# Softmax denominators of a fused attention and displacement kernel: copy and reciprocal at other steps, the last pair's without memory

## The edit

For pairs 0 to 4 the copy of the denominators moves to step 2 of the next pair (it was step 3 for pairs 0 to 3) and the reciprocal moves from step 2 to step 3, behind `add_up` and one `kv_stats` unit. In step 6 `k_scales` changes places with a `kv_stats` unit, in step 7 of the last pair `o_second` with the statistics of the next input. For pair 5 VectorE takes the reciprocal of all of `D_BANK` (128 x 512) from PSUM, TensorE spreads the four rows over the partitions with a matmul against ones into banks 6 and 7 (`r_spread`), ScalarE copies the pair's output from PSUM to `r_t` meanwhile, and VectorE multiplies the two; the transfers for this pair are gone. TensorE's order in `phase_c` changes: units 4 and 5, whose banks the spread uses, come behind.

```diff
@@ sync @@
-                d_rows(b, NP - 1)
-                r_write(b, NP - 1)
                 if with_next:
-                    stats_write(sp, "x", b + 1)
-                r_broadcast(b, NP - 1, later)
-                if with_next:
-                    stats_read(sp, "x", b + 1)
+                    stats_to_groups(sp, "x", b + 1)
@@ scalar @@
+            def o_evict_last(b):
+                act.wait_ge(s_pv, (b + 1) * (NT // 2))
+                act.wait_ge(s_olo, b * NP + NP - 1)
+                k = o_bank[(NP - 1) % 2]
+                nc.scalar.activation(r_t.rearrange("p (a n) -> p a n", a=2), ps[:, k:k + 2, :], ACT.Copy).then_inc(s_oev, 1)
...
-                        if p and m == (3 if p <= 4 else 2):
+                        if p and m == 2:
                             d_copy(b, p - 1, later)
...
             def span_end(b, later):
-                d_copy(b, NP - 1, later)
+                o_evict_last(b)
@@ vector @@
+            def d_reciprocal_last(b):
+                dve.wait_ge(s_d, b * NP + NP)
+                dve.wait_ge(s_dt, (b + 1) * NR * 64)
+                nc.vector.reciprocal(d_sb[:, :], ps[:, D_BANK, :]).then_inc(s_rlast, 1)
+
+            def o_normalise_last(b):
+                dve.wait_ge(s_oev, b + 1)
+                dve.wait_ge(s_rps, b + 1)
+                r2 = r_t.rearrange("p (a n) -> p a n", a=2)
+                nc.vector.tensor_tensor(r2, ps[:, D_BANK:D_BANK + 2, :], r2, ALU.mult).then_inc(s_on, 1)
...
-                        if m == 2:
+                        if m == 3:
+                            if p <= 4:
+                                kv_stats(b, nxt)
                             if p:
                                 d_reciprocal(b, p - 1)
-                            if p <= 4:
-                                kv_stats(b, nxt)
-                        if m == 3:
                             if p <= 4:
                                 kv_stats(b, nxt + 1)
                                 variances(b, p + 1)
...
                         if m == 6:
                             if p <= 3:
+                                k_scales(b, p + 1)
                                 kv_stats(b, nxt + 3)
-                                k_scales(b, p + 1)
...
                         if m == 7 and p:
+                            o_second(b, p - 1)
                             if p == NP - 1 and with_next:
-                                x_stats(b + 1, (0, 1))
-                            o_second(b, p - 1)
+                                x_stats(b + 1, range(3))
...
             def group_end(b, with_next):
                 if with_next:
-                    x_stats(b + 1, (2, 3))
-                d_reciprocal(b, NP - 1)
+                    x_stats(b + 1, (3,))
+                d_reciprocal_last(b)
                 if with_next:
-                    x_stats(b + 1, (4, 5))
+                    x_stats(b + 1, (4,))
+                o_normalise_last(b)
+                if with_next:
+                    x_stats(b + 1, (5,))
                     channel_aggregate("x", b + 1)
-                o_normalise(b, NP - 1)
+                o_second(b, NP - 1)
                 if with_next:
                     group_var(dve, "x", b + 1)
-                o_second(b, NP - 1)
-                if with_next:
                     group_spread_x(dve, b + 1, H_UP)
@@ tensor @@
+            def r_spread(b):
+                pe.wait_ge(s_rlast, b + 1)
+                for j in (0, 1):
+                    for s in (0, 1):
+                        row = 32 * (2 * s + j)
+                        last = nc.tensor.matmul(ps[s * HD:(s + 1) * HD, D_BANK + j, :], ones[row:row + 1, 0:HD],
+                                                d_sb[row:row + 1, :], start=True, stop=True)
+                last.then_inc(s_rps, 1)
+
             def phase_c(b):
                 pe.wait_ge(s_on, b * NP + NP - 1)
-                for u in range(2, 6):
-                    if u == 5:
-                        pe.wait_ge(s_dsb, b * NP + NP)
-                    project(b, u, range(CT - 2))
+                project(b, 2, range(CT - 2))
+                project(b, 3, range(2))
+                r_spread(b)
+                project(b, 3, range(2, CT - 2))
                 pe.wait_ge(s_olo, b * NP + NP - 1)
-                for u in range(6):
+                for u in range(4):
                     project(b, u, [CT - 2])
+                pe.wait_ge(s_on, b * NP + NP)
+                for u in (4, 5):
+                    project(b, u, range(CT - 1))
                 pe.wait_ge(s_olo, b * NP + NP)
                 for u in range(6):
                     project(b, u, [CT - 1])
```

More of the change, by code:

```diff
@@ L47, in gn_attention_displace @@
     NP = NH // 2
+    NR = NP - 1
     G = 32
@@ L247, in gn_attention_displace @@
         s_r = sem("s_r")
+        s_rlast = sem("s_rlast")
+        s_rps = sem("s_rps")
+        s_oev = sem("s_oev")
         s_on = sem("s_on")
@@ L403, in d_rows @@
             def d_rows(b, p):
-                sp.wait_ge(s_dsb, b * NP + p + 1)
+                sp.wait_ge(s_dsb, b * NR + p + 1)
                 for g in range(4):
@@ L409, in r_write @@
             def r_write(b, p):
-                sp.wait_ge(s_rt, b * NP + p + 1)
+                sp.wait_ge(s_rt, b * NR + p + 1)
                 sp.dma_start(r_rows.rearrange("s (a n) -> (s a) n", n=2 * N // P), dt_sb[:, :]).then_inc(s_rrow, 16)
             def r_broadcast(b, p, later):
-                sp.wait_ge(s_rrow, (b * NP + p) * 16 + 16)
+                sp.wait_ge(s_rrow, (b * NR + p) * 16 + 16)
                 if later or p:
@@ L611, in d_copy @@
                 act.wait_ge(s_d, b * NP + p + 1)
-                if later or p:
-                    act.wait_ge(s_dt, (b * NP + p) * 64)
+                if p:
+                    act.wait_ge(s_dt, (b * NR + p) * 64)
+                elif later:
+                    act.wait_ge(s_rps, b)
                 nc.scalar.activation(d_sb[:, :], ps[:, D_BANK, :], ACT.Copy).then_inc(s_dsb, 1)
@@ L807, in d_reciprocal @@
             def d_reciprocal(b, p):
-                dve.wait_ge(s_dt, (b * NP + p) * 64 + 64)
+                dve.wait_ge(s_dt, (b * NR + p) * 64 + 64)
                 nc.vector.reciprocal(dt_sb[:, :], dt_sb[:, :]).then_inc(s_rt, 1)
+            def d_reciprocal_last(b):
[7 more added lines that the diff above has]
+                nc.vector.tensor_tensor(r2, ps[:, D_BANK:D_BANK + 2, :], r2, ALU.mult).then_inc(s_on, 1)
             def o_normalise(b, p):
-                dve.wait_ge(s_r, (b * NP + p) * 32 + 32)
+                dve.wait_ge(s_r, (b * NR + p) * 32 + 32)
                 r2 = r_t.rearrange("p (a n) -> p a n", a=2)
@@ L1140, in weigh @@
                 if m >= MD[p]:
-                    if m == MD[p] and (later or p):
-                        pe.wait_ge(s_dsb, b * NP + p)
+                    if m == MD[p] and p:
+                        pe.wait_ge(s_dsb, b * NR + p)
+                    if m == MD[p] and p == 0 and later:
+                        pe.wait_ge(s_rlast, b)
                     last = denominators([ring_of(p, s, m) for s in (0, 1)], m == MD[p], False)
```

## What the kernel has to compute

```python
def attention(xn, W_qkv, W_proj, b_proj):       # xn: group norm of x
    q, k, v = heads(tokens(xn) @ W_qkv.T)       # 12 heads of 64, N = 1024 tokens
    scores = var(v) @ var(k).T * hd ** -0.5     # variances over the 64 channels of a head
    attn = softmax(scores, axis=-1)             # exp / sum: the denominators
    return image((attn @ v) @ W_proj.T + b_proj)

x = x + attention(gn(x), W_qkv, W_proj, b_proj)
x = x + displace(gn(x), offset)                 # shift of each channel, then a separable 3 x 3 blur
```

## The kernel as it stood

| what | value |
|---|---|
| median of 3 runs | 2263.07 us (2258.71 to 2267.14) |
| profiled execution, its own time | 2257.91 us |
| its span in the profile | 2256.3 us |
| TensorE matmul busy | 2036.6 us, 90% |
| VectorE busy | 1676.5 us, 74% |
| ScalarE busy | 1179.1 us, 52% |
| granted TensorE clock, whole span | 0.956 |
| granted clock, 1080 to 1096 us (a group's end) | 1.00 |
| granted clock, 1096 to 1108 us (behind it) | 0.72 |
| VectorE waiting at the 48 reciprocals | 174.4 us, longest 10.0 |
| TensorE reaches `phase_c` of one group | 1081.51 us |

### Profiler output for the unedited kernel

One profiled execution on the slowest core, in us unless ns is written; L12 is line 12 of the kernel. 1 busy time (PEld: TensorE's weight loads), 2 busy tenths in 40 slices (PEclk: granted clock), 3 DMA queues, 4 the chain that ended last, 5 costly groups with the idle time before them and its releaser, 6 DMA issues.

```text
span 2256.3 us, 36312 instructions
## 1 busy us (share of the span) xinstructions
PE 2036.6 (90%) x13036; PEld 1118.5 (50%) x13036; DVE 1676.5 (74%) x3695; ACT 1179.1 (52%) x1285; POOL 192.3 (9%) x215
## 2 busy tenths in 40 slices
PE   3899999998999999999899989999899999999970
PEld 2665346552655436563375625655265543665330
DVE  7676566986678865887668976698668886688837
ACT  5466525664266742667336752566426674265701
POOL 2000000110001100110000100011000110011001
PEclk7999999999999999999999999999999999999995
DMA  6311302334023521335113350233412342133304
GB/s 241 132 49 58 95 11 95 114 115 131 11 100 118 160 68 39 104 110 173 30 53 118 114 161 11 95 114 120 126 31 84 120 163 57 39 119 118 104 20 168
DMA packets 106989, 219.14 MB, mean 97 GB/s; under 512 B 53024, under 2 KB 53792, under 8 KB 106784
## 3 DMA queue, kind: packets, MB, share of 16 engines
q1 hardware_dynamic: 74816, 100.12, 15.1%
q0 software_dynamic: 25920, 94.38, 11.4%
q10 hardware_dynamic: 6048, 22.02, 2.9%
HBM read 158.28 MB, written 57.80 MB: 96 GB/s over the span
## 4 chain that ended last, share of the span: by engine, by line
PE 37%; DVE 27%; DMA 13%; ACT 10%; issue 8%; SPq 3%; POOL 1%; DVEq 0%; ACTq 0%; POOLq 0%
PE ps L1150 13%; PE ps L1135 12%; DVE bt L805 10%; PE ps L1096 9%; ACT ring L607 8%; DVE st L754 6%; DMA a_sb<-a_rows 3%; DMA dt_sb<-d_sb 3%; PE ps L1117 3%; SPq L407 3%; DMA bt<-r_rows 2%; DMA a_rows<-at 2%; DVE bt L849 2%; DVE bt L846 1%; DVE bst_x L728 1%
## 5 line engine op out<-in xcount | busy, mean ns | idle before, releaser
L607 ACT ACTIVATE ring<-a_sb,coef 128x1024 f32<-128x1024 f32 x768 | 810.7, 1136 | 48.5 <-DMA a_sb<-a_rows 33.1
L1096 PE MATMUL ps<-wkv_hi,h_sp 128*128 128x256 f16 x4608 | 786.8, 276 | 11.8 <-DVE h_sp L745 9.9
L1135 PE MATMUL ps<-ring,xv 128*64 128x512 f32 x3072 | 704.0, 606 | 1.4
L1096 PE MATMUL ps<-wkv_lo,h_sp 128*128 128x256 f16 x2304 | 634.7, 275 | 0.0
L1096 PEld LDWEIGHTS ps<-wkv_hi,h_sp 128*128 128x128 f16 x4608 | 455.5, 99 | 103.4 <-issue 31.8
L805 DVE TENSOR_TENSOR bt<-bt,ring 128x1024 f32<-128x1024 f32 x416 | 487.7, 1212 | 1.4 <-ACT ring L607 1.4
L1135 PEld LDWEIGHTS ps<-ring,xv 128*64 128x64 f32 x3072 | 210.0, 139 | 421.3 <-issue 386.5
L591 ACT ACTIVATE xv<-ps 128x256 f32<-128x256 f32 x192 | 73.5, 383 | 653.2 <-DVE st L754 653.2
L1150 PE MATMUL ps<-xv,wp_hi 128*128 128x512 f16 x1152 | 358.9, 389 | 41.0 <-DVE xv L820 28.3
L754 DVE BATCH_NORM_STATS2 st<-ps 128x6 f32<-128x64 f32 x1536 | 216.5, 209 | 57.8 <-PE ps L1096 56.9
L1096 PEld LDWEIGHTS ps<-wkv_lo,h_sp 128*128 128x128 f16 x2304 | 227.8, 99 | 28.1
(11 more groups left out here) (122 smaller groups left out, 1341.3 us busy)
## 6 DMA issues: line engine op xcount, KB each, us to landing
a_sb<-a_rows SPq DMA_DIRECT2D x96, 512.0 KB, 4.8
xv<-in_x POOLq DMA_DIRECT2D x48, 512.0 KB, 3.7
bt<-r_rows SPq DMA_DIRECT2D x96, 256.0 KB, 3.9
h_sp<-in_x ACTq DMA_DIRECT2D x42, 512.0 KB, 4.1
shift_rows<-bt POOLq DMA_DIRECT2D x42, 512.0 KB, 2.9
out<-xv POOLq DMA_DIRECT2D x42, 512.0 KB, 2.9
shift_rows<-ring SPq DMA_DIRECT2D x12, 528.0 KB, 14.0
xv<-in_L_conv_W_qkv SPq DMA_DIRECT2D x4, 1152.0 KB, 8.9
```

What stands on the lines that cost most here:

```text
L607: nc.scalar.activation(ring_of(p, s, m), a_sb[:, h % 4, :], ACT.Exp, scale=coef[:, h, m:m + 1]).then_inc(s_exp, 1)
L1096: last = nc.tensor.matmul(ps[:, kv_bank[u % 2], half * 2 * P:(half + 1) * 2 * P], h_sp[:, k, hp, m * P:(m + 1) * P], wkv[wpart][:, k, q * ...
L1135: last = nc.tensor.matmul(ps[s * HD:(s + 1) * HD, o_bank[p % 2] + j, :], v_sb[:, p, m, s * HD:(s + 1) * HD], ring_of(p, s, m)[:, j * HALF: ...
```

## Timing with the edit

New time over old: 0.9701, so faster.

| | before | after |
|---|---|---|
| median of the runs | 2261.9 us (4 runs) | 2195.25 us (4 runs, 2189.54 to 2199.01) |
| ratio, 95% interval | | 0.9701 [0.9671, 0.9731] |
| profiled execution, own time | 2257.91 us | 2193.13 us |
| span | 2256.3 us | 2191.6 us |
| granted TensorE clock | 0.956 | 0.975 |

The account below looks back on a forecast made before the run. The prediction took TensorE to bound the kernel, busy 2036.6 of 2256.3 us. Gains of 45 us inside groups and 32 us at eight group ends sum to 77 us, so 2186 us, between 2163 and 2222.

Parts of the forecast that it names:

- TensorE bounds the kernel, and the change shortens the two chains that it waits for: Whole kernel: TensorE busy 2036.6 of 2256.3 us; its largest waits, 58.7 us for `kmx` and 28.3 for last `o_sp`, shorten.
- The wait at the reciprocal goes, by copy and reciprocal together: Inside a group: VectorE's 3.29 us wait at every pair's reciprocal goes, and `kmx` comes about 2.7 us sooner.
- 45 of the 58.7 us vanish: all waits under 2.7 us, and the 4.2 us ones shrink to 1.5: Inside a group, TensorE's waits for `kmx`: those under 2.7 us vanish, the longest shrinks from 4.2 to 1.5; 45 us gained.
- At the group's end 6.7 us go for 4 us net, 32 us for eight groups: Group end: a 4.49 us stall and some 2.2 us of lowered clock go, less spread and reciprocal wait; net 4 us.
- The reciprocal of 512 columns takes about 3.2 us: Last pair, VectorE: about 3.2 us at 5.9 ns an element, from 253 ns at 16 and 164 ns at one.
- The spread takes 1.8 us: Group end, TensorE: four spreading matmuls take 1.8 us, by the rate of 7.09 us for sixteen.
- Under 1 us is lost waiting for it: Group end: the reciprocal, from 1081.8, ends near 1085, where TensorE reaches the spread; under 1 us lost.
- The statistics of the next input stay off the path: Group end: the next input's statistics end later, but skip the queue behind the broadcast and stay off the path.
- The strongest way to a slower kernel, a reciprocal of over 12 us: Group end: reciprocal over 12 us holds the spread ahead of ready matmuls; extra 11 us a group, about 2275 us; slower 0.02.

## Afterwards

### Why the forecast of the time was right, and which of its terms were off

The main cause of the measured gain is that VectorE's reciprocals of pairs 0 to 4 no longer stand ahead of ready work. Before, VectorE, which runs its instructions in program order, stood at these 40 reciprocals for 136.1 us until the rows of the denominators had landed (at all 48 for 174.4 us). The statistics behind them, which TensorE needs for the transposition of `kmx`, came late with it. With the reciprocal behind one more addition and a statistics unit the wait fell to 18.5 us in 15 of the 40. The moves inside a group alone took the kernel to 2213.05 us (ratio 0.9769, 52 us gained); the last pair's new path alone to 2243.51 us (0.9903, 22 us); both together to 2195.25 us against 2261.9 (0.9701, 67 us).

Of the moves inside a group the reciprocal's is shown to matter by itself: put back alone, it costs 20 us (2214.95 us). The copy put back alone costs nothing (2197.7 us), nor does `k_scales` (2192.46 us). But the moves stand in for each other in part. With the reciprocal at its old step, the earlier copy, the later first statistics unit and `k_scales` still give 28.6 us together (2214.95 us, against 2243.51 with all four at their old places). No run takes these three apart.

The forecast was 2186 us, 77 us gained, as 45 inside a group and 32 at the groups' ends. The first part was worth 52 and the second 22, each alone; their sum of 74 us is 7 more than the 67 measured together, which is within the intervals. So the time was met in part because two errors of opposite sign partly cancelled. Point by point:

- *TensorE bounds the kernel, and the change shortens the two chains that it waits for*: right for both chains. Its waits for `kmx` fell from 58.7 to 20.9 us, those for the last pair's output from 28.3 us to none. But "bounds" was too strong for the kernel before: of the chain of work that ended last TensorE had 37% and VectorE 27%, and after the change 69% and 11%.
- *The wait at the reciprocal goes, by copy and reciprocal together*: right in the outcome, but the late reciprocal does it without the early copy. With the copy alone put back the kernel took 2197.7 us (ratio 0.9697), the same. With the reciprocal alone put back it took 2214.95 us (0.9788), and VectorE stood 3.0 us at each on average in spite of the early copy: in the pair whose timeline was read, the copy comes behind exponentials that wait, through an eviction, for VectorE's own statistics.
- *45 of the 58.7 us vanish: all waits under 2.7 us, and the 4.2 us ones shrink to 1.5*: the step that was mis-sized in its parts. TensorE's seven waits of about 3 us stand in pair 0, where no reciprocal is taken at all, and 20.9 us of them stayed. The waits of about 4.15 us in pair 4 went wholly: in the group that was read `kmx` is now ready 1.2 us before TensorE comes for it, so against TensorE it comes over 5 us sooner, and not 2.7. VectorE now waits for TensorE's projections instead (80.7 us at its statistics in all, against 56.9). So 37.8 us went, 28.8 of them in pair 4 of seven groups. A term was left out that made good for it: behind one 4.15 us stall sixteen records took 4.96 us at a granted clock of 0.76, and 3.65 us at 1.00 after. With the moves alone the matmuls' busy time fell by 15.2 us (known to several us only) beside 38.6 us of waits.
- *At the group's end 6.7 us go for 4 us net, 32 us for eight groups*: too large; the last pair's path alone gave 22 us. The 4.49 us stall of one group was taken for all eight; the seven that the view of waits has are 28.3 us, 4.0 on average, and some are only 2.1 to 2.9 us. The lost clock was not paid behind all of them either: the granted clock was 0.70 to 0.81 in the 8 to 10 us behind five of the seven, and 1.00 behind two (stalls of 2.9 us).
- *The reciprocal of 512 columns takes about 3.2 us*: right, it takes 3.345 us. *The spread takes 1.8 us*: 1.09 us. *Under 1 us is lost waiting for it*: too small; 11.4 us in six groups, up to 3.5 us each, 1.4 us on average over eight. In one group VectorE began the reciprocal 2.3 us after TensorE began `phase_c` (1054.19 against 1051.92), where the forecast had it 0.3 us after. Four tiles of the next input's statistics (4.84 us) stood right ahead of it, and a wait of 4.59 us for the broadcast of pair 4 further up (to 1043.39); no run moved either.
- *The statistics of the next input stay off the path*: right for TensorE. VectorE has 36.7 us of new waits for what they send round, and TensorE's waits for the next `h_sp` are 10.2 us against 9.9.
- *The strongest way to a slower kernel, a reciprocal of over 12 us*: it did not happen, at 3.3 us.

The matmuls behind the 4.49 us stall start 0.40 to 0.43 us apart in the trace of before (1100.42, 1100.82, 1101.25; granted clock 0.72), and those ahead of it about 0.22 us apart (granted clock 1.00). The Trainium skill, page "TensorE: Matmul & The Clock Gate", section "Wait — 56ns, not 53.3ns?", gives 426.7 ns at 1.2 GHz and 215.7 ns at 2.4 GHz for 512 columns; this trace agrees.

### What to carry to other kernels

An instruction that waits for a transfer belongs behind work of its engine that is ready while the transfer is under way, above all where another engine waits for that work. Here the step at which the transfer was sent off then no longer mattered; with the instruction at its early place it may have. Where nobody waits for the work behind it, such a wait can be free: with the reciprocal taken in pair 5 alone put back, VectorE stood 23 us longer at its reciprocals and the kernel took 2194.44 us, the same.

When such a stall of an in-order engine is priced, look at which occurrences it can have caused (a pair that takes no reciprocal has waits of another origin), and look in the trace for the clock behind each stall that goes. A sum over the groups' ends is taken from the view of waits, and not from the row of one of them.

### What the runs showed of the hardware that was not expected

The time of a reciprocal grows nearly in a straight line with its columns: this is the group of the form of 512 columns from PSUM in the changed kernel. The forms of 16 columns and of one, both from SBUF, took 253 and 164 ns in the kernel before.

```profile
L823 DVE RECIPROCAL d_sb<-ps 128x512 f32<-128x512 f32 x8 | 26.8, 3345 | 7.4 <-PE ps L1138 7.4
```

The slope is 5.9 ns a column from one to 16 and 6.2 from 16 to 512. As a whole it is 6.5 ns an element of a partition (3345 over 512), against 1.2 ns for the additions (1214 ns over 1024). The Trainium skill, page "VectorE: DVE Perf Modes", section "First, the fixed hardware budget", says that the reciprocal is an iterative division with a repeat count of 8; the measured form is 5.5 times as dear per element as an addition, which fits in kind and is less than eightfold.

Four spreading matmuls of one row and 512 columns in float32 took 1.09 us (eight records), where four of the sixteen weighing matmuls of 128 rows, which took 7.09 us, come to 1.8 us. They start at rows 0, 32, 64 and 96 and write two halves of 64 partitions each. The single row is not needed for that speed: the sums of the denominators, of 128 rows into four parts of 32 partitions, take as little in the changed kernel.

```profile
1044.97 1.06 PE L1138 MATMUL ps<-ring,ones 128*32 128x512 f32 x8
```

What makes either faster was not tried.
